# Expert blocks in the order of the chunk in which they began, and the last sums, shift and stores moved into the second expert stage

**Trace summary.** One profiled execution on the slowest core, in us unless ns is written; L12 is line 12 of the kernel. 1 busy time (PEld: TensorE's weight loads), 2 busy tenths in 40 slices (PEclk: granted clock), 3 DMA queues, 4 the chain that ended last, 5 costly groups with the idle time before them and its releaser, 6 DMA issues.

```text
span 1688.2 us, 34192 instructions
## 1 busy us (share of the span) xinstructions
PE 1426.2 (84%) x9656; PEld 1282.5 (76%) x9657; DVE 1281.0 (76%) x3315; ACT 942.9 (56%) x1435; POOL 879.4 (52%) x1056
## 2 busy tenths in 40 slices
PE   1899999998999994888888878999999989999900
PEld 0677777777999994777777866777777789999900
DVE  4688888875777765898998766888888767777657
ACT  3333333335777763887887863333333357777760
POOL 0444444443777763566666553444444437777710
PEclk9999999999999997899999988999999999999955
DMA  8411111125555553111111100111111155555489
GB/s 284 152 50 52 51 49 51 51 69 149 161 162 163 164 159 124 51 51 50 50 50 50 38 1 27 52 52 52 51 51 51 52 159 163 164 164 162 140 280 344
DMA packets 123829, 176.98 MB, mean 105 GB/s; under 512 B 12976, under 2 KB 105144, under 8 KB 123448
## 3 DMA queue, kind: packets, MB, share of 16 engines
q1 hardware_dynamic: 89384, 95.80, 19.9%
q0 software_dynamic: 25920, 71.86, 11.5%
q10 hardware_dynamic: 8448, 8.39, 1.4%
HBM read 95.78 MB, written 86.70 MB: 108 GB/s over the span
## 4 chain that ended last, share of the span: by engine, by line
PE 37%; issue 18%; POOL 14%; DVE 13%; DMA 11%; ACT 4%; SPq 1%; POOLq 1%; DVEq 1%; ACTq 0%
PE bank L701 10%; PE bank L703 9%; PE bank L702 9%; DMA lists<-a_rows,a_slots 7%; POOL lists L422 6%; POOL results L434 3%; PE bank L837 3%; DVE X L1250 3%; DMA f_yf<-results 2%; ACT a_rows L547 2%; PE bank L937 2%; DVE a_gate_u L1091 1%; DVE X L1334 1%; ACT a_uh L498 1%; POOL a_rows L417 1%
## 5 line engine op out<-in xcount | busy, mean ns | idle before, releaser
L434 POOL DMA_INDIRECT results<-b_yb,b_goal x284 | 325.9, 1147 | 174.9 <-issue 115.5
L422 POOL DMA_INDIRECT lists<-a_rows,a_slots x256 | 258.1, 1008 | 148.2 <-POOL a_rows L417 105.3
L498 ACT ACTIVATE a_uh<-a_gate_u 128x512 fp32r<-128x512 f32 x128 | 77.0, 625 | 224.8 <-PE bank L703 190.5
L701 PE MATMUL bank<-a_sw2h,a_uh 128*128 128x256 f32 x512 | 152.3, 297 | 47.4 <-DVE a_xtl L965 40.2
L965 DVE TENSOR_TENSOR b_htl<-b_hb,b_hth 128x512 fp32r<-128x512 f32 x142 | 98.5, 694 | 120.8 <-ACT b_hth L498 120.8
L701 PE MATMUL bank<-b_xbth,b_w1h 128*128 128x256 f32 x568 | 171.5, 302 | 0.0
L703 PE MATMUL bank<-b_xbth,b_w1l 128*128 128x256 f32 x568 | 160.1, 282 | 0.0
L702 PE MATMUL bank<-b_xbtl,b_w1h 128*128 128x256 f32 x568 | 160.0, 282 | 0.0
L701 PE MATMUL bank<-ew_h,b_hth 128*128 x568 | 159.6, 281 | 0.1
L703 PE MATMUL bank<-ew_h,b_htl 128*128 x568 | 158.7, 279 | 0.0
L702 PE MATMUL bank<-ew_l,b_hth 128*128 x568 | 158.5, 279 | 0.0
(11 more groups left out here) (202 smaller groups left out, 4774.6 us busy)
## 6 DMA issues: line engine op xcount, KB each, us to landing
b_xb<-lists SPq DMA_DIRECT2D x142, 264.0 KB, 3.0
t_yg<-results SPq DMA_DIRECT2D x32, 512.0 KB, 4.3
f_yf<-results SPq DMA_DIRECT2D x32, 512.0 KB, 10.9
X<-in_L_attn_x SPq DMA_DIRECT2D x16, 512.0 KB, 4.4
out<-X ACTq DMA_DIRECT2D x16, 512.0 KB, 7.1
results<-b_yb,b_goal POOLq DMA_INDIRECT x284
lists<-in_c_fill SPq DMA_DIRECT2D x16, 264.0 KB, 4.2
w_raw_ew<-in_L_ffn_ew SPq DMA_DIRECT2D x2, 2048.0 KB, 14.1
```

Of the source, the lines that this page charges most:

```text
L422: pool.indirect_dma_start(out=lists, out_offset=bass.IndirectOffsetOnAxis(ap=slots[:, q, k, j:j + 1], axis=0), in_=rows[:, q, j, :], in_of ...
L434: pool.indirect_dma_start(out=results, out_offset=bass.IndirectOffsetOnAxis(ap=goal[:, u, blk:blk + 1], axis=0), in_=YB[:, u % 4, blk, :], ...
L498: return act.activation(o, i, ACT.Copy)
L701: pe.matmul(o, a("h"), b("h"), start=first, stop=False)
```

**Timings so far.**

| | us |
|---|---|
| median of three runs (1681.56 to 1691.38) | 1690.46 |
| the profiled execution | 1690.4 |
| its span | 1688.2 |
| PE busy | 1426.2 (84%) |
| DVE busy | 1281.0 (76%) |
| ACT busy | 942.9 (56%) |
| POOL busy | 879.4 (52%) |

**Reference program.**

```python
def ffn(x):                    # x: 8192 tokens x 256
    shared = silu(x @ sw1) * (x @ sw3) @ sw2          # 512 hidden
    s = sigmoid(x @ router_w.T)                       # 8 experts
    idx = top_k(s + router_bias, 2)
    gates = s[idx] / (s[idx].sum() + 1e-9)
    y[e] = gelu(x @ ew1[e]) @ ew2[e]                  # 256 hidden
    return shared + sum(gates[k] * y[idx[k]] for k in (0, 1))

x = x + 0.5 * ffn(layernorm(x))
n = layernorm(x)
x = x + n + irfft(cumsum(fk * fv) * conj(fq))         # fk, fv, fq: rfft of n @ W.T; fk, fq divided by abs
x = x + 0.5 * ffn(layernorm(x))
```

**Patch.**

`places` keeps the fill of the eight lists after each chunk (`hist`), and `block_table` now orders the blocks by the chunk in which their first row was written, over 16 x 8 values instead of 8. It runs at the head of the last step of stage A and no longer in the middle of it. The two results of a token now lie side by side in `results`, so one load fetches both. In the second stage B each step also does, for one tile: the shift (ScalarE, block step minus 8), the load of its results (SyncE, minus 20), and the two gated sums (VectorE, minus 19); every fourth step stores a chunk. The stage B loops run on to the end of the tiles, and the separate last stage is gone.

```diff
+WAY, LOAD, ADD, SHIFT = 10, 20, 19, 8
...
-        res_d = results[0:2 * TOKENS, :].rearrange("(k t p) d -> p k t d", p=P, k=2)
+        res_d = results[0:TOPK * TOKENS, :].rearrange("(t p k) d -> p t (k d)", p=P, k=TOPK)
...
+                def last_part(n, slot, q):
+                    apart(sp)
+                    if inside(n - WAY, PAIRS):
+                        done = (slot + 2) % 4
+                        sp.wait_ge(s_ysc[done], (q + (slot + 2) // 4) * 32 + (YW[done] - 32 * (WAY // 4 + 1) + 32))
+                        apart(sp)
+                    if inside(n - LOAD - 4, TILES):
+                        sp.wait_ge(s_fc, n - (LOAD + 3))
+                        apart(sp)
+                        if slot == 3:
+                            c = q - (LOAD // 4 + 1)
+                            sp.dma_start(out_d[:, bass.ds(c * J, J), :], X[:, bass.ds(c * J, J), :]).then_inc(s_store, 16)
+                    if inside(n - LOAD, TILES):
+                        sp.dma_start(YT[slot][:], res_d[:, bass.ds(n - LOAD, 1), :]
+                                     .rearrange("p a d -> p (a d)")).then_inc(s_f[slot], 16)
...
+                    if layer and inside(s - SHIFT, TILES):
+                        if isinstance(s, int) and s == SHIFT:
+                            act.wait_ge(s_xout, 4 * CH)
+                        xt = X[:, bass.ds(s - SHIFT, 1), :].rearrange("p a d -> p (a d)")
+                        act.activation(xt, xt, ACT.Identity,
+                                       bias=shift_a[:, bass.ds(s - SHIFT, 1)]).then_inc(s_full, 1)
...
+                    ch.link(dve.tensor_copy(hist[:, bass.ds(c, 1), :], carry[:].unsqueeze(1)))
...
+                    ch.link(dve.tensor_tensor_scan(cum[:, 1:1 + G], ones_f, used, 0.0, ALU.mult, ALU.add))
+                    ch.settle()
+                    ch.link(dve.tensor_tensor(at[:, 0:G], at[:, 0:G], cum[:, 0:G], ALU.subtract))
...
+                def last_tile(s, u, q):
+                    t, slot = s - ADD, (u + 12 - ADD % 12) % 4
+                    xt = X[:, bass.ds(t, 1), :].rearrange("p a d -> p (a d)")
+                    dve.wait_ge(s_full, s - (ADD - 1))
+                    dve.wait_ge(s_f[slot], (q * 3 + ((u + 24 - ADD) // 4 - 5)) * 16)
+                    apart(dve)
+                    for k in range(TOPK):
+                        ins = dve.scalar_tensor_tensor(xt, YT[slot][:, k * D:(k + 1) * D], gates[:, k, bass.ds(t, 1)], xt,
+                                                       ALU.mult, ALU.add)
+                        if k == 0:
+                            ch.link(ins)
+                            ch.settle()
+                    ins.then_inc(s_fc, 1)
...
-            act.wait_ge(s_xout, 4 * CH)
-            run_steps(act, add_shift, 0, 2, CH, CH, 2)
...
-            dve.wait_ge(s_xout, 4 * CH)
-            run_steps(dve, last, 0, 4, CH, CH, 4, ch, 28)
```

More of the change, by code:

```diff
@@ L52 @@
 TINY = 1e-30
-DVE_A, DVE_T, POOL_T, ACT_T = 84, 36, 20, 8
+DVE_A, DVE_T, POOL_T, ACT_T = 86, 36, 20, 8
 C_ID, C_TRI, C_ONE, C_RESE, C_RESJ = 0, 128, 256, 384, 416
-C_BASE, C_ONE8, C_COL, C_END = 448, 456, 464, 465
+C_BASE, C_STEP, C_COL, C_END = 448, 456, 464, 465
 def constants():
@@ L70, in constants @@
     c[:, C_BASE:C_BASE + E] = np.arange(E) * CAP
-    c[:, C_ONE8:C_ONE8 + E] = 1.0
+    c[:, C_STEP:C_STEP + E] = 1.0
+    c[:, C_STEP + E - 1] = 1 - E
     c[:, C_COL] = p * BR
@@ L83, in constants @@
     inv[NF] = (1.0 - 2.0 * (np.arange(D) % 2)) / D
[L84 to L89, removed]
+    tok = (TOPK * (p[:, None] + P * np.arange(TILES)[None, :])).astype(np.float32)
+    fill = np.zeros((2 * SPARE, ROW), np.float32)
+    fill[:, D] = TOPK * TOKENS + np.arange(2 * SPARE)
     sign = ((1.0 - 2.0 * (np.arange(D) % 2)) / D).astype(np.float32).reshape(1, D)
-    return {"c_main": c, "c_sign": sign, "c_fwd": fwd, "c_inv": inv, "c_tok": tok.reshape(P, 2 * TILES), "c_fill": fill}
+    return {"c_main": c, "c_sign": sign, "c_fwd": fwd, "c_inv": inv, "c_tok": tok, "c_fill": fill}
 class Tally:
@@ L153, in build @@
         cst = sb("cst", [P, C_END], F32)
-        tok = sb("tok", [P, 2 * TILES], I32)
+        tok = sb("tok", [P, TILES], F32)
+        hist = sb("hist", [P, CH, E], F32)
         tri_b = sb("tri_b", [P, P], BF16)
@@ L203, in build @@
         slots = place("a", "slots", [P, 2, 2, J], I32, where["inc_b"] + 4 * J * E)
-        calc, blocks = small[:, 0:2].rearrange("p a j e -> p (a j) e"), small[:, 2].rearrange("p j e -> p (j e)")
+        blocks = small[:, 2].rearrange("p j e -> p (j e)")
+        plan = place("p", "plan", [P, 7, CH * E + E], F32, where["xth"])
         raw_sw = [{1: place("w", "raw_sw1", [P, 2 * FS], F32, where["rows"]),
@@ L229, in build @@
         FK = place("t", "fk", [P, J, D], F32)
-        YG = place("t", "yg", [P, 2, J, D], F32)
+        YG = place("t", "yg", [P, J, TOPK, D], F32)
         XN = place("t", "xn", [P, J, D], F32)
@@ L240, in build @@
         RB = place("t", "rb", [P, 2 * J, NF + 1], F32)
-        YF = place("f", "yf", [P, 4, 2, J, D], F32)
+        YT = [place("b", f"yt{i}", [P, TOPK * D], F32, at[i]) for i in range(4)]
         bank = ctx.enter_context(nc.psum_tensor("bank", [P, 8, 512], F32))
@@ L315, in _ @@
                              src.rearrange("e (k p) n -> p (e k) n", p=P)).then_inc(s_raw_e[i], 16)
-            fill = c_fill.bitcast(F32)
+            fill = c_fill
             sp.dma_start(lists[E * CAP:E * CAP + SPARE, :], fill[SPARE:2 * SPARE, :]).then_inc(s_spare, 16)
@@ L339, in step @@
                 def step(n, slot, q):
[L340 to L345, removed]
+                    if inside(n, PAIRS):
+                        atleast(sp, s_goal, n + (p0 - 3) if not isinstance(n, int) or n >= 4 else 0)
+                        row = sp.value_load(table[0:1, bass.ds(n, 1)], min_val=0, max_val=E * CAP + SPARE - BR)
+                        sp.dma_start(XB[:, slot, :, :], lists[bass.ds(row, BR), :]
+                                     .rearrange("(b p) r -> p b r", p=P)).then_inc(s_xb[slot], 16)
+                    if layer:
+                        last_part(n, slot, q)
+                def last_part(n, slot, q):
[13 more added lines that the diff above has]
+                                     .rearrange("p a d -> p (a d)")).then_inc(s_f[slot], 16)
+                if layer == 0:
+                    run_steps(sp, step, 0, 4, PAIRS - 3, PAIRS, 4)
+                else:
+                    run_steps(sp, step, 0, LOAD + 4, PAIRS - 3, TILES + LOAD + 4, 4)
             def results_in(layer):
@@ L358, in load_results @@
                 atleast(sp, s_comb, c)
-                for k in range(2):
-                    sp.dma_start(YG[:, k, :, :], res_d[:, k, bass.ds(c * J, J), :]).then_inc(s_yg, 16)
+                sp.dma_start(YG[:].rearrange("p j k d -> p j (k d)"),
+                             res_d[:, bass.ds(c * J, J), :]).then_inc(s_yg, 16)
                 if isinstance(c, int) and c == 0:
@@ L368, in _ @@
             phase_b(1)
[L369 to L377, removed]
             sp.wait_ge(s_store, 16 * CH)
@@ L416, in step @@
                                 atleast(pool, s_scat[h], g * 64 + 32 * k)
-                                ch.link(pool.tensor_copy(rows[:, q, 2 * h:2 * h + 2, D:D + 1].bitcast(I32),
-                                                         tok[:, bass.ds(c * J + (k * TILES + 2 * h), 2)].unsqueeze(2)))
+                                number = rows[:, q, 2 * h:2 * h + 2, D:D + 1]
+                                if k == 0:
+                                    ch.link(pool.tensor_copy(number, tok[:, bass.ds(c * J + 2 * h, 2)].unsqueeze(2)))
+                                else:
+                                    apart(pool)
+                                    ch.link(pool.tensor_scalar(number, number, 1.0, 1.0, ALU.add, ALU.mult))
                                 ch.settle()
@@ L600, in step @@
                         copy(HT["h"][:, u % 4].rearrange("p m t -> p (m t)"), HB[:, par]).then_inc(s_hh, 1)
+                    if layer and inside(s - SHIFT, TILES):
[4 more added lines that the diff above has]
+                                       bias=shift_a[:, bass.ds(s - SHIFT, 1)]).then_inc(s_full, 1)
                 act.wait_ge(s_table, layer + 1)
                 act.wait_ge(s_hps, M * CH * (layer + 1))
-                run_steps(act, step, -2, 12, PAIRS - 11, PAIRS, 12)
+                run_steps(act, step, -2, 12, PAIRS - 11, TILES + SHIFT if layer else PAIRS, 12)
             def attention(s, par, half):
@@ L793, in step @@
                         hidden(s, par, 2)
-                    if isinstance(s, int) and s == CH - 1:
-                        table_rows()
                     if nxt:
@@ L799, in step @@
                         hidden(s, par, 3)
+                    if isinstance(s, int) and s == CH - 1:
+                        table_rows()
                     if nxt:
@@ L1104, in block_table @@
                 def block_table():
```

(67 more changed lines are left out.)

**Estimate beforehand.** The prediction took loads and stores to bound the kernel's last stage, and VectorE to set the changed second stage B's step. Its sum: 1690.5 - 63 + 14 + 4 = 1645 us, range 1631 to 1664.

**Outcome.** Run time went down by 2.7%.

| | before | after |
|---|---|---|
| median, us (8 runs each) | 1685.66 | 1640.27 |
| lowest to highest | 1681.56 to 1691.38 | 1638.68 to 1642.97 |
| span of the profiled execution | 1688.2 | 1639.5 |

The ratio is 0.9726, with a 95% interval of 0.971 to 0.9743. The median of 1685.66 us for the kernel before is that of its three first runs and of five more, taken beside the changed kernel; the prediction had started from the 1690.46 us of the first three.

The account below looks back on a forecast made before the run.

Parts of the forecast that it names:

- The removed tail: After the last result scatter: of 73 us, 10 us stay for a load, sums and a store; 63 us saved.
- VectorE as the engine that sets the stage: Second stage B: two sums a block make VectorE set a 3.5 to 3.6 us step, not 3.27; 14 us back.
- The 4 us for table and copies: Longer block table, twice, and copy of the fills, 32 times: 4 us added, a guess.
- The way to the other side: Second stage B: sums lengthen the VectorE-TensorE-ScalarE ring and GpSimd's scatters, 1.3 us a block; 1700 us; no own chance.

**Why the prediction was right.**

- **The main cause.** The kernel before ended in a stage in which TensorE was idle and the DMA engines moved 382 GB/s: 75.3 us passed from the start of the last result scatter to the end. With the chunk order of the blocks, all but the last tiles' results are complete while blocks are still computed, and in the changed kernel only 15.0 us follow that scatter. These 60.3 us are the gain. With the last part put back behind the stage and all else of the change kept, the kernel took 1689.01 us beside 1686.86 us of the kernel before; the new order and the paired results bring nothing on balance.
- **The removed tail, forecast at 63 us, was 60.** The forecast counted one round of load, sums and store behind the last results, 10 us after they had landed. The trace shows two rounds: a load of 4.32 us, sums, then the last tile's load of 3.46 us, which SyncE issues only when an earlier sum is done. After the start of the last scatter 15.0 us remain; with the 2.4 us that a scatter took to land in the kernel before, that is 12.6 us instead of 10.
- **VectorE as the engine that sets the stage: right in kind, too large in size.** The forecast was 14 us given back, by a step of 3.5 to 3.6 us instead of 3.27; the stage grew by 5.6 us. With 28 matmuls to a block, 1234 of them in 150 us are a step of 3.40 us. The forecast's own rows said so: sums of 1.0 us against 0.9 us of waiting add 0.1 to 3.27; for the rest, up to 3.5 or 3.6 us, it gave no row. VectorE filled its idle time nearly to the end: its wait for the high part of the hidden rows went from 12.3 us in 50 to 0.4 us in 150. That its sums make the longer stage is shown by one run: with one of the two sums left out, the stage took 223.1 us, as before the change, and all 1281 matmuls were back in 150 us, at 281 GB/s. How the sums do it is only read from the trace. A gapless round on VectorE lasts 3.35 us where the step before was 3.28 (1281 matmuls in 150 us), which makes about 3.6 us over 52 blocks, by estimate. The other 2 us are probably block rows that come late, since SyncE issues their loads in order with its waits for the sums; TensorE waited 2.6 us for them in 150. With the loads of results cut from 512 to 8 columns, but both sums kept, the stage still took 229.0 us at 195 GB/s, with one wait of 1.95 us for rows in it; so the amount of transfers isn't needed for a longer stage, but a share of it, up to about 3 us, isn't ruled out.
- **The 4 us for table and copies, a guess, stands for 5.5 us, and only partly for its reasons.** The second stage B started 5.5 us later: 2.1 and 4.6 us, as follows, less 1.2 us by which the first slots came sooner. From the last slots to that start it took 24.3 us instead of 22.2, by the longer table, for which TensorE waits at the end of stage A: 6.3 us in one wait against 5.0 in two. The granted clock was 0.78 and 0.71 in the two windows of 10 us from 1360, with TensorE busy for 3.73 us of the first, against 0.83 and 1.00 before the change. The Trainium skill, "TensorE: Matmul & The Clock Gate", Part 1, says that TensorE's clock halves after idling; the trace agrees, as the granted clock falls with the idle time here and reads 0.50, the level of 1.2 GHz, from 1630 us on, where TensorE has nothing to do. The 16 chunks of the stage took 328.5 us from first to last slots instead of 323.9; moving the copy of the fills off the chain brought that to 327.4, where kernels with the copy on it took 327.6 to 328.5. The copy is thus at most a small part, and the rest stays open.
- **The sum held because its errors partly cancel, and that is luck.** The forecast took 3 us too much off the tail, charged 8 us too much to the stage and 1.5 us too little to its start: 45 us less in all, where the two spans differ by 48.7. The medians, of eight runs each, differ by 45.4 (1685.66 to 1640.27), since the profiled execution of the kernel before (1690.4) lay above its median. The forecast of 1645 started from 1690.46; the ratio is 0.9726.
- **The way to the other side did not open.** It needed 1.3 us more for each block; the step grew by 0.13 us. GpSimd's scatters hardly lengthened: from 1450 to 1600 us they took 1192 ns on average (104.88 us for 88) against 1161 (106.78 us for 92).

**What to carry to other kernels.**

A stage bound by transfers behind one bound by TensorE can be taken in almost whole, if the order of the work lets its inputs be complete early; look at what order the consumer needs before speeding either stage up. Price each operation taken in against the idle time of its own engine in one step: here 1.0 us against 0.9 us, so 0.1 us a block, close to the 0.13 us measured. Look also at the queue into which the new waits go: here it also issues the loads of block rows, and some of them came late. And what is left of the tail can be a chain of loads and sums in one in-order queue: count its rounds.

**What was not expected of the hardware.**

- With results paired, and the last stage apart, loads and stores together moved 400 GB/s for one core, where two separate loads for the same rows gave 382; the tail was 4.5 us shorter, about 3 us of it by this rate.
- With one sum left out, TensorE stayed full (1281 matmuls in 150 us, as before) at a DMA share of 0.90 and 281 GB/s beside it.
- A table of 128-column operations, some 4 us on VectorE, cost 9 us more in all (1649.25 against 1640.27, medians) in the middle of a step than at its head. The traced execution was only 3.4 us longer, with TensorE's waits of 3.9 and 3.5 us in place of one of 6.3; the rest is unexplained.
